# Bias additions moved from one-row matmuls to GpSimd and VectorE, table fetches and scatters moved, in a four-layer graph network on one Trainium2 core

## The edit

The bias rows of projections and routers are loaded as tiles of 125 equal rows. In the three projections with a plain residual add (`onto`), GpSimd adds the bias to each residual tile, and VectorE's combination waits for that; in the last projection VectorE adds it to the product first (`lift`); in routers the copy of the logits becomes an add. In `network` VectorE adds gate times bias to the accumulator, 25 operations for each expert, before the expert sums. `collect` is gone: each table is fetched inside a norm stage, and the scatters of the GAT's table are split over three stages (190, 35, and the rest) where they were split over two (210 and the rest).

```diff
 class Tail:
-        self.brow = s.sb("tl_brow", [1, wide]) if row is not None else None
+        self.bias = s.sb("tl_bias", [P, wide]) if row is not None else None
...
-            sp.dma_start(self.brow[:], self.row).then_inc(self.loaded, 16)
+            sp.dma_start(self.bias[:], self.row.rearrange("o f -> (o f)").partition_broadcast(P)).then_inc(self.loaded, 16)
...
-            self.finish(V, t, self.ps_p[t % 2]).then_inc(self.finished, 1)
+            self.finish(V, t, self.ps_p[t % 2], self.bias).then_inc(self.finished, 1)
...
-                if self.row is not None:
-                    M.matmul(self.ps_p[t % 2][:, n0:n1], self.c["ones"][0:1, 0:P], self.brow[:, n0:n1], start=True, stop=False)
 def turn_project(...):
+                if row is not None:
+                    sp.dma_start(bias[:], row.rearrange("o f -> (o f)").partition_broadcast(P)).then_inc(rowed, 16)
...
+                    if onto is not None:
+                        pool.wait_ge(rowed, 16)
+                        for t in range(T):
+                            to = onto[:, t * wide:(t + 1) * wide]
+                            nc.gpsimd.tensor_tensor(to, to, bias[:], ALU.add).then_inc(laid, 1)
                     program(pool)
...
-                    if row is not None:
-                        nc.tensor.matmul(ps[t % 2][:, 0:wide], c["ones"][0:1, 0:P], brow[:], start=True, stop=False)
...
+                        if onto is not None:
+                            dve.wait_ge(laid, t + 1)
                         dve.wait_ge(multiplied, t + 1)
-                        combine(V, t, ps[t % 2][:, 0:wide]).then_inc(combined, 1)
+                        if lift is not None:
+                            if t == 0:
+                                dve.wait_ge(rowed, 16)
+                            V.tensor_tensor(lift[t % 2][:], product, bias[:], ALU.add).then_inc(lifted, 1)
+                            dve.wait_ge(lifted, t + 1)
+                            product = lift[t % 2][:]
+                        combine(V, t, product).then_inc(combined, 1)
 def gamma_norm(...):
                 end.sync(sp)
+                sp.dma_start(fetch.rec[:], fetch.by_lane()).then_inc(fetched, 16)
                 end.store(sp)
+                sp.wait_ge(fetched, 16)
 def network(...):
-        b2 = s.sb("b2", [experts, D])
+        b2 = s.sb("b2", [P, experts * D])
...
-                    tiles_loop(act, copy_gate)
...
-                    tiles_loop(pe, bias_part)
-                    pe.wait_ge(bias_kept, T + 1)
...
-                    tiles_loop(dve, keep_bias)
-                    dve.wait_ge(bias_kept, T + 1)
+                for e in range(experts):
+                    for t in range(T):
+                        if e > 0:
+                            dve.wait_ge(laid, T * (e - 1) + t + 1)
+                        to = acc[:, t * D:(t + 1) * D]
+                        nc.vector.scalar_tensor_tensor(to, b2[:, e * D:(e + 1) * D], gate[0:P, t * experts + e:t * experts + e + 1], to,
+                                                       ALU.mult, ALU.add).then_inc(laid, 1)
+                dve.wait_ge(laid, T * experts)
-DST3_AT = 210
+DST3_AT = (190, 225)
...
-                collect(nc, "collect", [by_src, by_dst3])
```

More of the change, by code:

```diff
@@ L263, in scatters @@
     return program
-def collect(nc, name, tables):
-    transfer(nc, name, [(t.rec[:], t.by_lane()) for t in tables])
 class Places:
@@ L1439, in _ @@
                 edge_steps(pe, steps, body)
[L1444 to L1448, removed]
 def norm_turn(nc, c, name, src, dst, xt, gamma=None, beta=None, table=None, side=()):
@@ L1649, in vector @@
         if 0 <= t < T and self.weights and self.finish_on == "dve":
+            if t == 0:
+                dve.wait_ge(self.loaded, self.loads)
             dve.wait_ge(self.multiplied, t + 1)
-            self.finish(V, t, self.ps_p[t % 2]).then_inc(self.finished, 1)
+            self.finish(V, t, self.ps_p[t % 2], self.bias).then_inc(self.finished, 1)
     def scalar(self, act, i):
@@ L1681, in scalar @@
                 act.wait_ge(self.sent[t % RING], 16 * (t // RING))
-            self.finish(A, t, self.ps_p[t % 2]).then_inc(self.finished, 1)
+            self.finish(A, t, self.ps_p[t % 2], self.bias).then_inc(self.finished, 1)
     def matmul(self, pe, i):
@@ L1708, in matmul @@
                         self.xt[:, k * N + t * P:k * N + (t + 1) * P]
-                    ins = M.matmul(self.ps_p[t % 2][:, n0:n1], lhs, self.w[k][:, n0:n1], start=(k == 0 and self.row is None),
+                    ins = M.matmul(self.ps_p[t % 2][:, n0:n1], lhs, self.w[k][:, n0:n1], start=(k == 0),
                                    stop=(k == DC - 1))
@@ L1714, in turn_project @@
 def turn_project(nc, c, name, sources, wide, combine, before=None, roots=(), after=None, make=None, width=D, columns=None, mid=None, row=None,
-                 table=None, out=None, tail=None, side=()):
+                 table=None, out=None, tail=None, side=(), onto=None):
     cw = min(width, 128)
@@ L1728, in turn_project @@
         w = [s.sb(f"w{k}", [kp, wide]) for k, (_, kp, _, _) in enumerate(sources)]
-        brow = s.sb("brow", [1, wide]) if row is not None else None
+        bias = s.sb("bias", [P, wide]) if row is not None else None
+        lift = [s.sb(f"lift{u}", [P, wide]) for u in range(2)] if row is not None and onto is None else None
         buf = [s.sb(f"buf{u}", [P, width]) for u in range(3)]
@@ L1741, in turn_project @@
             "loaded", "steps", "made", "turned", "kept", "hidden", "relued", "multiplied", "combined", "tabled", "asked", "rooted"))
+        rowed, laid, lifted = s.sem("rowed"), s.sem("laid"), s.sem("lifted")
         end = Tail(nc, c, s, **tail) if tail is not None else None
@@ L1744, in turn_project @@
             combined = end.settled
-        loads = 16 * (len(sources) + (row is not None) + (columns is not None) + (3 if mid is not None else 0))
+        loads = 16 * (len(sources) + (columns is not None) + (3 if mid is not None else 0))
         back = 0 if make is None else 2 if mid is None else 3
@@ L1758, in _ @@
                     sp.dma_start(w[k][:], wd).then_inc(loaded, 16)
-                if row is not None:
-                    sp.dma_start(brow[:], row).then_inc(loaded, 16)
                 if end is not None:
@@ L1769, in _ @@
                     sp.wait_ge(tabled, 16 * (T // RING))
-            if side:
+            if side or onto is not None:
                 @block.gpsimd
                 def _(pool):
+                    if onto is not None:
[3 more added lines that the diff above has]
+                            nc.gpsimd.tensor_tensor(to, to, bias[:], ALU.add).then_inc(laid, 1)
                     program(pool)
@@ L1849, in project @@
                             lhs = src[0:kp, ch * N + t * P:ch * N + (t + 1) * P]
-                        ins = nc.tensor.matmul(ps[t % 2][:, 0:wide], lhs, w[k][:], start=(k == 0 and row is None),
+                        ins = nc.tensor.matmul(ps[t % 2][:, 0:wide], lhs, w[k][:], start=(k == 0),
                                                stop=(k == len(sources) - 1))
@@ L1880, in _ @@
                     if 0 <= t < T:
+                        product = ps[t % 2][:, 0:wide]
+                        if onto is not None:
+                            dve.wait_ge(laid, t + 1)
                         dve.wait_ge(multiplied, t + 1)
-                        combine(V, t, ps[t % 2][:, 0:wide]).then_inc(combined, 1)
+                        if lift is not None:
+                            if t == 0:
+                                dve.wait_ge(rowed, 16)
[3 more added lines that the diff above has]
+                        combine(V, t, product).then_inc(combined, 1)
                     if end is not None:
@@ L2003, in _, with gamma_norm @@
                         end.vector(dve, i)
-def gamma_norm(nc, c, name, y, gamma, beta, x, tail, side=()):
+def gamma_norm(nc, c, name, y, gamma, beta, x, tail, fetch):
     with Stage(nc, name) as s:
@@ L2018, in gamma_norm @@
         end = Tail(nc, c, s, **tail)
-        program = scatters(nc, s, side)
+        fetched = s.sem("fetched")
         with s.block() as block:
@@ L2169, in network @@
         b1 = s.sb("b1", [128, experts * fc])
-        b2 = s.sb("b2", [experts, D])
-        gt = s.sb("gt", [experts, RING * P]) if gate is not None else None
-        gs = [s.sb(f"gs{u}", [P, experts]) for u in range(RING)] if gate is not None else None
+        b2 = s.sb("b2", [P, experts * D])
         h = [s.sb(f"h{q}", [128, jh * GROUP]) for q in range(2)]
@@ L2181, in network @@
         summed = s.sem("summed")
-        go, g_copied, g_turned, g_kept, biased, bias_kept = (s.sem(n) for n in (
-            "go", "g_copied", "g_turned", "g_kept", "biased", "bias_kept"))
+        go, laid = s.sem("go"), s.sem("laid")
         def ycols(k):
@@ L2204, in _ @@
```

(31 more changed lines are left out.)

## What the kernel has to compute

```python
x = x + gnn0(norm(x))                       # h_neigh @ W_neigh.T + h @ W_self.T + b_self
x = x + ffn0(norm(x))                       # router: h @ gate_w + gate_b, 8 experts
# layer 1, graph attention
out = out.reshape(n, 256) @ Wo_w + Wo_b
out = layernorm(residual + out, ln1_g, ln1_b)
ffn = gelu(out @ ffn_w1 + ffn_b1) @ ffn_w2 + ffn_b2
out = layernorm(out + ffn, ln2_g, ln2_b)
# layer 1, router: x @ Wg.T + bg
# layer 2, graph block
out = relu(h7 @ W1 + b1) @ W2 + b2
# layer 2, feed-forward: two of eight experts, w_dense is the gate
y = gelu(xf @ W1[e] + b1[e]) @ W2[e] + b2[e];   out = sum_e w_dense[:, e] * y_e
# layer 3, graph block
relu(concat([x, x1, x2]) @ Wfc + bfc)
# layer 3, router: an edge softmax over 32768 edges (a GAT), then four experts
```

## The kernel as it stood

| what | value |
|---|---|
| median of 3 runs | 7467.6 us (7465.4 to 7475.17) |
| profiled execution's own time | 7495.89 us |
| its span in the profile | 7493.4 us |
| mean granted TensorE clock | 0.753 |
| TensorE matmul busy | 5078.4 us, 68% |
| VectorE busy | 4033.3 us, 54% |
| GpSimd busy | 3452.5 us, 46% |
| ScalarE busy | 1338.8 us, 18% |

### Its profile

The page is one execution under the profiler, slowest core; times in us unless marked ns, Lnnn a source line. Parts: engine busy times, 40 slices in busy tenths (PEclk is TensorE's granted clock), DMA queues, the critical chain, the costliest instruction groups (busy, mean ns, idle before and its releaser), DMA issues. The chain is left out here.

```text
span 7493.4 us, 102368 instructions
## 1 busy us (share of the span) xinstructions
PE 5078.4 (68%) x23864; PEld 3722.8 (50%) x23865; DVE 4033.3 (54%) x12932; ACT 1338.8 (18%) x4519; POOL 3452.5 (46%) x3971
## 2 busy tenths in 40 slices
PE   5774557876888789776994557764443337568965
PEld 3113335555666677455883335453333334347954
DVE  7895553147999999433105554244443331566632
ACT  0000002133333222122221003120010001232111
POOL 3726771116666577211116773017756770571013
PEclk6896778998999999577997777775555555675577
DMA  0003332326666444003553332001121110100045
GB/s 28 2 4 89 104 104 49 120 74 195 212 213 211 141 128 128 21 14 117 192 176 109 105 104 47 11 19 52 52 42 28 26 26 14 14 8 2 0 133 175
DMA packets 326956, 616.47 MB, mean 82 GB/s; under 512 B 93790, under 2 KB 211387, under 8 KB 316560
## 3 DMA queue, kind: packets, MB, share of 16 engines
q0 software_dynamic: 149360, 314.71, 16.0%
q1 hardware_dynamic: 177036, 299.40, 11.9%
q10 hardware_dynamic: 404, 0.59, 0.0%
HBM read 505.74 MB, written 108.70 MB: 82 GB/s over the span
## 5 line engine op out<-in xcount | busy, mean ns | idle before, releaser
L685 PE MATMUL sum_ps<-sum_rows,sum_oh 128*125 128x257 f32 (+1 forms) x1760 | 636.7, 525 | 524.6 <-DMA sum_rows<-z,sum_idx_s 240.2
L685 PEld LDWEIGHTS sum_ps<-sum_rows,sum_oh 128*125 128x125 f32 x1760 | 431.9, 257 | 728.6 <-issue 452.1
L585 POOL DMA_INDIRECT sum3a_rows<-z,sum3a_idx_s x440 | 418.0, 950 | 590.2 <-ACT sum3a_rec_s L571 457.6
L247 POOL DMA_INDIRECT sorted_by_src<-graph_by_src_records,graph_by_src_row x416 | 438.5, 1054 | 398.9 <-POOLq L61 162.7
L1129 DVE TENSOR_REDUCE scores_top<-scores_ps 125x8 f32<-125x1024 f32 x440 | 534.3, 1216 | 43.1 <-PE scores_ps L1203 22.0
L1017 POOL DMA_INDIRECT scores_rows<-kv,scores_idx_s x440 | 419.4, 953 | 256.0 <-issue 193.1
L585 POOL DMA_INDIRECT sum3b_rows<-z2t,sum3b_idx_s x440 | 417.0, 948 | 189.7 <-issue 117.4
L585 POOL DMA_INDIRECT sum_rows<-z,sum_idx_s x440 | 417.4, 949 | 157.2 <-issue 129.1
L585 POOL DMA_INDIRECT sum_rows<-y,sum_idx_s x440 | 418.0, 950 | 145.2 <-issue 126.1
L685 PE MATMUL sum3a_ps<-sum3a_rows,sum3a_oh 128*125 128x128 f32 x880 | 225.9, 437 | 343.3 <-DMA sum3a_rows<-z,sum3a_idx_s 321.2
L685 PE MATMUL sum3b_ps<-sum3b_rows,sum3b_oh 128*125 128x64 f32 x880 | 211.6, 421 | 354.4 <-DMA sum3b_rows<-z2t,sum3b_idx_s 266.3
(11 more groups left out here) (642 smaller groups left out, 11723.1 us busy)
## 6 DMA issues: line engine op xcount, KB each, us to landing
net1r_w<-in_L_ffn_W SPq DMA_DIRECT2D x64, 1024.0 KB
v_sorted<-scores_rows SPq DMA_DIRECT2D x110, 512.0 KB, 4.6
att_rows<-v_sorted SPq DMA_DIRECT2D x110, 512.0 KB
net_w<-in_L_ffn_W SPq DMA_DIRECT2D x60, 512.0 KB
net_w<-in_L_ffn_w SPq DMA_DIRECT2D x16, 1024.0 KB
out<-net1r_y SPq DMA_DIRECT2D x32, 256.0 KB, 6.4
out<-net_y SPq DMA_DIRECT2D x28, 256.0 KB, 4.0
sum_rows<-y,sum_idx_s POOLq DMA_INDIRECT x440
```

The costliest lines, as they stand in the source:

```text
L247: pool.indirect_dma_start(table.sorted_d, bass.IndirectOffsetOnAxis(ap=table.row[:, n:n + 1], axis=0), table.records[:, n * FIELDS:(n + 1) ...
L585: pool.indirect_dma_start(rows[st.slot][:].rearrange("p (u f) -> p u f", u=BATCH)[:, u, 0:width], None, table, bass.IndirectOffsetOnAxis(a ...
L685: ins = nc.tensor.matmul(ps[st.slot % 2][:, u * 512:u * 512 + wide], oh[st.slot][:, u * 128:u * 128 + P], rows[st.slot][:, u * wide:(u + 1 ...
```

## Forecast, written ahead of the run

The prediction took the bias loop to stand on the networks' path and TensorE to pace the projections' tiles. Savings of 120 + 55 + 10 + 5 + 10 = 200 us gave 7268 us, range 7215 to 7325 us.

## Timing with the edit

The edit saved 3.6% of the run time.

| | before | after |
|---|---|---|
| median of 4 runs | 7471.39 us (7465.4 to 7493.11) | 7204.22 us (7203.71 to 7205.27) |
| ratio after to before | | 0.9638, 95% interval 0.9618 to 0.9657 |
| span of the profiled execution | 7493.4 us | 7201.7 us |
| TensorE matmul busy | 5078.4 us | 4841.8 us |
| GpSimd busy | 3452.5 us | 3530.5 us |

The account below looks back on a forecast made before the run.

Parts of the forecast that it names:

- Bias loop: In the two dense networks, 25 serial rounds of 2.66 us ahead of the first expert go: 60 us saved per network, 120 us together.
- The few microseconds allowed for weight loads: In the networks, a few of the loop's about 66 us come back, as expert weights load with nothing in front.
- One-row matmuls: Bias matmuls of 75.8 us in three output projections and 17.9 us in the head; pipelining hides part: 55 and 10 us saved.
- The router's bias: In the norm stages, the router's one-row matmuls hide behind VectorE, so removing them saves nothing.
- The extra VectorE add in the last projection: In the third output projection, one more VectorE add of 0.42 us per tile, covered by VectorE's wait for the product.
- Fetch of the tables: The fetch of the two tables stands in a gap of 7.65 us: 5 us saved.
- Scatters: Twenty scatters fewer beside the attention may give 10 us, called unproven.
- The way to slower: GpSimd adds of about 12 us gate three stages' tiles, 300 us each, ending near 7870 us; slower by over 0.2%: chance 0.03.

## Review

### Why the gain was larger than forecast

**The main cause.** Two serial costs went: the networks' bias loop, and one-row matmuls on the engine that paces the projections. With the loop alone put back the kernel took 7329.92 us, 126 us above the changed one's 7204.22 us; with the one-row matmuls alone put back 7317.24 us, 113 us above. Twenty scatters moved out of the attention gave another 24 us. Together 263 us of the 267 us. The 67 us beyond the forecast are mostly the one-row matmuls, 113 us where 65 us were forecast; the scatters gave 14 us more than forecast, and the bias loop 6 us.

**Bias loop, forecast 60 us a network: right.** The argument was that 25 rounds of 2.66 us stand ahead of the first expert and that the VectorE operations in their place run beside TensorE. The stages fell from 161.1 to 99.5 us and from 248.2 to 186.8 us. The few microseconds allowed for weight loads that now stand in front of the experts are there too: 66 us of loop gave 61 us, and TensorE's first expert matmul now waits for its weights until 9.7 us after the start of the stage.

**One-row matmuls, forecast 55 us in three projections and 10 us in the head: wrong, this is the failed step.** The forecast took the busy time of the bias matmuls, 75.8 us and 17.9 us, and cut it down because pipelined matmuls overlap. Put back, together with the routers' one-row matmuls, which had been counted as nothing, they cost 113 us. Busy time cut down for overlap was thus the wrong price: a tile of the first projection grew by 1.3 us, with 1.07 us of bias matmuls in it. Three things were missed, all of them to the same side.

- A one-row matmul slows the matmuls beside it. In the first projection the distance from tile to tile was 3.86 us with one-row biases and 2.55 us without: 1.3 us, of which the projection's bias takes 0.62 us and the router's 0.31 us from start to start. The rest, 0.4 us, is lost in the products and transposes beside them. The same bias matmuls with 128 rows, the bias repeated on 128 partitions against weights of 1/128, gave 3.20 us, so half of the cost is that of one row.
- The router's bias was counted as nothing, since VectorE paces the norm stages. It also stands in the first projection, where TensorE paces; and the norm stage itself took 76.5 us before, 70.9 us after the change and 76.6 us with the one-row matmuls put back, though VectorE was busy for 56, 55 and 56 us in it.
- The clock. In the profiled executions with one-row matmuls the second projection ran at the 1.2 GHz level (means of 0.50 before and 0.51 with the matmuls put back) and took 108 us, with TensorE busy in 101 us of them; without them, or with 128 rows in each, its mean was 0.86 and 0.91 and its length 63 and 59 us. When twenty scatters were put back ahead of it, which left TensorE 33.1 us without work there, it still took 63 us, so an idle stretch ahead is not the reason. The last projection rose from 0.55 to 0.91 when each bias matmul had 128 rows, and from 174 to 112 us; in the changed kernel it is 139 us at 0.61. What kept it lower there is not shown: that kernel differs from the one with 128-row matmuls by their absence and by the extra VectorE add.

The kernel with 128-row bias matmuls took 7200.37 us in all, 3.9 us less than the changed kernel, which the intervals do not tell apart. So in sum it was not moving the bias to GpSimd and VectorE that paid in the projections, but no longer having matmuls of one row. By stage it was not the same: without bias matmuls the first projection was 13.9 us and the head 10.3 us shorter than with 128 rows, the second projection 4.4 us and the last 27.1 us longer.

The Trainium skill (TensorE: Matmul & The Clock Gate, Why this matters for your kernels) says that a single matmul over 32 rows takes the same time as one over 128. No run here has 32 rows; for one row, in float32, the trace shows no such thing: 0.31 us a pass at the 2.4 GHz level, where one over 128 rows takes 0.22 us. The same page of the Trainium skill (Part 1: The HAM clock gate) says that "the default state is throttled, and activity releases the throttle"; here a stretch in which TensorE was busy for 101 of 108 us stayed at the low level, so the trace does not bear that out by itself.

**The extra VectorE add in the last projection, said to be covered by its wait: only in part.** The router's matmul of a tile waited 0.60 us for VectorE before and 1.07 us after, so part of what the bias matmul gave back went there.

**Fetch of the tables, forecast 5 us: right in size.** The gap of 7.65 us became 0.80 us.

**Scatters, forecast 10 us and called unproven: mis-sized.** The attention stage fell by 22.4 us, and twenty scatters put back cost 24 us. In the kernel before, VectorE had no work for 26.73 us between the attention and the second projection, while GpSimd went on issuing a scatter every 1.27 us; twenty of them are 25 us. This row of the timeline, with that pace, would have priced the term:

```profile
3053.22 0.36 DVE L2953 TENSOR_SCALAR l1p_inv<-l1g_attended 125x200 f32<-125x200 f32 x1 [26.73 <-PEq L61]
```

**The way to slower, GpSimd adds of 12 us each that gate the tiles:** the 12 us stood in no row. The adds took 0.72 us each, and held VectorE up four times in the three projections that have them, for 8.6 us in all.

**Open.** The profiled executions of the two kernels that keep one-row matmuls in the projections and run the second one at the low level lie 18 to 22 us above their medians, and each was the slowest of its four runs. That the other executions run part of that projection at the high level would fit, but no trace shows it; so the 45 us that this projection lost are those of the profiled executions, and how much of the 113 us is the clock is not known. Why a matmul of one row takes longer and goes with the low level, no run shows.

### What to carry to other kernels

A small matmul on the engine that paces a stage costs what the distance from tile to tile changes by, not its busy time: read starts, and compare them with the neighbours' starts in a tile without it. Before moving a one-row bias off TensorE, try it with all 128 rows; and when work is added beside a stage, look for the engine that ends the stage last, by the idle time of the others ahead of the next one.

### What the runs showed of the hardware that was not expected

- One float32 pass of one row and 256 columns stood for 0.31 us at the 2.4 GHz level, one of 128 rows for 0.22 us.
- A stage with more matmuls can be shorter: the second projection had 250 matmul records with 128-row biases and took 58.9 us at a clock of 0.91; without bias matmuls, with the bias added on GpSimd, it had 200 and took 63.3 us at 0.86. The last one went from 112.1 to 139.2 us in the same way, but with one more VectorE add in each tile.
- GpSimd's add of 125x256 float32 took 0.72 us, VectorE's 0.42 us.
